# Attention with 16 heads, two at a time: each head's scores in a PSUM bank of its own, and the second head's rotation shared by three engines

## The edit

The scores of head h now lie in bank `BS[h]`, and are formed, reduced and exponentiated head by head: TensorE begins the first head when its two sums are there. VectorE takes four maxima (one for each head and half) where it took two. For the second head, ScalarE adds the bias to q and k (`biased`, behind the exponentials), GpSimd multiplies both by the cosine in one instruction, and VectorE multiplies by the sine from SBUF in two instructions of 64x512 elements; GpSimd adds as before.

```diff
--- before.py
+++ after.py
@@ -1453,17 +1453,19 @@
     turned, crossed = [sb(f"turned{h}", [P, 2, TB]) for h in range(HG)], [sb(f"crossed{h}", [P, 2, TB]) for h in range(HG)]
     qk = [sb(f"qk{i}", [P, HG, 2, TB]) for i in range(2)]
     v = [sb(f"v{i}", [P, NT, GW]) for i in range(2)]
+    biased = sb("biased", [P, 2, TB])
     mx, sm, rec = sb("max", [P, NT, HG]), sb("sum", [P, NT, HG]), sb("rec", [P, NT, HG])
     pr, pT, oT = sb("probs", [P, HG, 3 * P]), sb("probs_turned", [P, HG, 3 * P]), sb("oT", [P, HG, TB])
 
     s_mask = signal("mask_narrowed", 2)
     s_qk, s_v, s_vc = signal("qk", HG), signal("v", 1), signal("v_copied", 1)
-    s_t, s_rope = signal("turn_parts", 6 * HG), signal("turned", 2 * HG)
-    s_s, s_mx, s_neg, s_e = signal("scores", 2), signal("max", 2), signal("neg", 1), signal("exp", 4)
+    s_t, s_rope = signal("turn_parts", 6), signal("turned", 2 * HG)
+    s_b, s_t1, s_c1 = signal("second_head_biased", 2), signal("second_head_turned", 1), signal("second_head_crossed", 2)
+    s_s, s_mx, s_neg, s_e = signal("scores", HG), signal("max", 2 * HG), signal("neg", HG), signal("exp", 4)
     s_rec, s_p, s_pt, s_ptc = signal("rec", 1), signal("probs", 4), signal("probs_turned", HG), signal("probs_copied", HG)
     s_o, s_oc, s_out = signal("o", 1), signal("o_copied", HG), signal("out", 1)
     s_kept, s_bo, s_add = signal("x_kept", 1), signal("bo_added", 1), signal("added", 1)
-    BQK, BV, BS1, BS0, BO, BPT, BOUT = [bank[0], bank[1]], bank[2], bank[3], bank[4], bank[2], [bank[5], bank[6]], bank[7]
+    BQK, BV, BS, BO, BPT, BOUT = [bank[0], bank[1]], bank[2], [bank[3], bank[4]], bank[2], [bank[5], bank[6]], bank[7]
     block = ctx.enter_context(nc.Block())
 
     def heads(ap):
@@ -1473,7 +1475,7 @@
         return pr[:, h, 0:P] if t == 0 else pr[:, h, P:3 * P]
 
     def scores_of(t, h):
-        return heads(BS0[:, 0:HG * P])[:, h, :] if t == 0 else heads(BS1)[:, h, :]
+        return BS[h][:, 0:P] if t == 0 else BS[h][:, P:3 * P]
 
     @block.tensor
     def _(pe):
@@ -1482,8 +1484,10 @@
             if i == 0:
                 pe.wait_ge(landed[0], 16)
                 pe.wait_ge(landed[1], 16)
-            if n >= 1:
-                pe.wait_ge(*s_t.at(n - 1, 6 * (h + 1)))
+            if n >= 1 and h == 0:
+                pe.wait_ge(*s_t.at(n - 1, 6))
+            if n >= 1 and h == 1:
+                pe.wait_ge(*s_b.at(n - 1, 2))
             for m, w in enumerate((wq, wk)):
                 for k in range(2):
                     ins = pe.matmul(BQK[h][:, m * TB:(m + 1) * TB], w[:, k, i * HD2:(i + 1) * HD2], xT[:, k, :], start=(k == 0), stop=(k == 1))
@@ -1505,9 +1509,9 @@
                 pe.wait_ge(*s_mask.at(0, 2))
             else:
                 pe.wait_ge(*s_e.at(n - 1, 4))
-            pe.wait_ge(*s_rope.at(n, 2 * HG))
-            for t in range(NT):
-                for h in range(HG):
+            for h in range(HG):
+                pe.wait_ge(*s_rope.at(n, 2 * (h + 1)))
+                for t in range(NT):
                     s = scores_of(t, h)
                     pe.matmul(s, ident16[:, :], tri16[:, (1 - t) * P:], start=True, stop=False)
                     ins = pe.matmul(s, q[:, h, 0, t * P:(t + 1) * P], q[:, h, 1, 0:(t + 1) * P], start=False, stop=True)
@@ -1570,9 +1574,15 @@
         for n in range(STEPS):
             for h in range(HG):
                 if n >= 2:
-                    pool.wait_ge(*s_s.at(n - 2, 2))
+                    pool.wait_ge(*s_s.at(n - 2, HG))
+                if h == 1:
+                    pool.wait_ge(*s_b.at(n, 2))
+                    pool.tensor_tensor(turned[1][:, :, :], biased[:, :, :], cosT.rearrange("p (m t) -> p m t", m=1).broadcast_to([P, 2, TB]), ALU.mult).then_inc(s_t1.sem, 1)
+                    pool.wait_ge(*s_t1.at(n, 1))
+                    pool.wait_ge(*s_c1.at(n, 2))
                 for m in range(2):
-                    pool.wait_ge(*s_t.at(n, 6 * h + 3 * (m + 1)))
+                    if h == 0:
+                        pool.wait_ge(*s_t.at(n, 3 * (m + 1)))
                     pool.tensor_tensor(qk[n % 2][:, h, m, :], turned[h][:, m, :], crossed[h][:, m, :], ALU.add).then_inc(s_rope.sem, 1)
             if n == 0:
                 pool.wait_ge(*s_kept.at(0, 1))
@@ -1587,11 +1597,11 @@
             act.copy(v[n % 2][:, :, :], BV.rearrange("p (t i) -> p t i", t=NT)).then_inc(s_vc.sem, 1)
 
         def exp(n):
-            act.wait_ge(*s_neg.at(n, 1))
             if n >= 1:
                 act.wait_ge(*s_pt.at(n - 1, HG))
-            for t in range(NT):
-                for h in range(HG):
+            for h in range(HG):
+                act.wait_ge(*s_neg.at(n, h + 1))
+                for t in range(NT):
                     act.activation(probs_of(n, t, h), scores_of(t, h), ACT.Exp, scale=SCALE, bias=mx[:, t, h:h + 1], accum_out=sm[:, t, h:h + 1]).then_inc(s_e.sem, 1)
 
         def copy_probs(n):
@@ -1608,12 +1618,24 @@
             for h in range(HG):
                 act.activation(oT[:, h, :], heads(BO)[:, h, :], ACT.Identity, bias=bv[:, n * HG + h:n * HG + h + 1]).then_inc(s_oc.sem, 1)
 
+        def bias_second(n):
+            i = n * HG + 1
+            act.wait_ge(*s_qk.at(n, HG))
+            if n >= 1:
+                act.wait_ge(*s_t1.at(n - 1, 1))
+                act.wait_ge(*s_c1.at(n - 1, 2))
+            for m, b in enumerate((bq, bk)):
+                act.activation(biased[:, m, :], BQK[1][:, m * TB:(m + 1) * TB], ACT.Identity, bias=b[:, i:i + 1]).then_inc(s_b.sem, 1)
+
         act.preload_act_table_set("exp_and_others")
+        bias_second(0)
         act.copy(ident16[:, :], K["ident"]).then_inc(s_mask.sem, 1)
         act.copy(tri16[:, :], K["causal"]).then_inc(s_mask.sem, 1)
         copy_v(0)
         for n in range(STEPS):
             exp(n)
+            if n < LAST:
+                bias_second(n + 1)
             if n >= 1:
                 copy_v(n)
             copy_probs(n)
@@ -1633,12 +1655,12 @@
                 dve.scalar_tensor_tensor(crossed[h][to, m, :], src[frm, :], b[frm, i:i + 1], sinT[frm, :], ALU.add, ALU.mult).then_inc(s_t.sem, 1)
 
         def maxima(n):
-            dve.wait_ge(*s_s.at(n, 1))
-            dve.tensor_reduce(mx[:, 0, :], heads(BS0[:, 0:HG * P]), AX.X, ALU.max).then_inc(s_mx.sem, 1)
-            dve.wait_ge(*s_s.at(n, 2))
-            dve.tensor_reduce(mx[:, 1, :], heads(BS1), AX.X, ALU.max).then_inc(s_mx.sem, 1)
-            dve.wait_ge(*s_mx.at(n, 2))
-            dve.tensor_scalar(mx[:, :, :], mx[:, :, :], -SCALE, None, ALU.mult).then_inc(s_neg.sem, 1)
+            for h in range(HG):
+                dve.wait_ge(*s_s.at(n, h + 1))
+                for t in range(NT):
+                    dve.tensor_reduce(mx[:, t, h:h + 1], scores_of(t, h), AX.X, ALU.max).then_inc(s_mx.sem, 1)
+                dve.wait_ge(*s_mx.at(n, 2 * (h + 1)))
+                dve.tensor_scalar(mx[:, :, h:h + 1], mx[:, :, h:h + 1], -SCALE, None, ALU.mult).then_inc(s_neg.sem, 1)
 
         def probs(n):
             dve.wait_ge(*s_e.at(n, 4))
@@ -1649,16 +1671,25 @@
                     s = probs_of(n, t, h)
                     dve.tensor_scalar(s, s, rec[:, t, h:h + 1], None, ALU.mult).then_inc(s_p.sem, 1)
 
-        for h in range(HG):
-            for m in range(2):
-                turn(0, h, m)
+        def cross_second(n):
+            dve.wait_ge(*s_b.at(n, 2))
+            if n >= 1:
+                dve.wait_ge(*s_rope.at(n - 1, 2 * HG))
+            for a in range(2):
+                frm, to = slice(a * HALF, (a + 1) * HALF), slice((1 - a) * HALF, (2 - a) * HALF)
+                sin = sinT[frm, :].rearrange("p (m t) -> p m t", m=1).broadcast_to([HALF, 2, TB])
+                dve.tensor_tensor(crossed[1][to, :, :], biased[frm, :, :], sin, ALU.mult).then_inc(s_c1.sem, 1)
+
+        for m in range(2):
+            turn(0, 0, m)
+        cross_second(0)
         for n in range(STEPS):
             maxima(n)
             if n < LAST:
                 turn(n + 1, 0, 0)
             probs(n)
             if n < LAST:
-                turn(n + 1, 0, 1); turn(n + 1, 1, 0); turn(n + 1, 1, 1)
+                turn(n + 1, 0, 1); cross_second(n + 1)
         dve.wait_ge(*s_out.at(LAST, 1))
         dve.wait_ge(*s_bo.at(0, 1))
         dve.tensor_tensor(xres[:, :, :], xres[:, :, :], BOUT.rearrange("p (t d) -> p t d", t=NT), ALU.add).then_inc(s_add.sem, 1)
```

## The program it belongs to

```python
q = (h @ wq + bq).reshape(b, s, H, HD).transpose(0, 2, 1, 3)      # k and v likewise
q = q * cos + _rotate_half(q) * sin                               # k likewise
scores = jnp.einsum('bhqd,bhkd->bhqk', q, k) / math.sqrt(HD)
scores = jnp.where(causal[None, None], scores, jnp.finfo(jnp.float32).min)
probs = jax.nn.softmax(scores.astype(jnp.float32), axis=-1).astype(q.dtype)
out = jnp.einsum('bhqk,bhkd->bhqd', probs, v)
return out.transpose(0, 2, 1, 3).reshape(b, s, H * HD) @ wo + bo
```

## The kernel as it stood

| | us |
|---|---|
| median of 3 runs (lowest, highest) | 581.92 (579.66, 601.97) |
| the profiled execution, its own time | 580.49 |
| its span on the slowest core (all cores) | 578.7 (566.8 to 578.7) |
| first and last rotation of the attention phase (`mha_crossed`) begin at | 436.8, 530.8 |
| one step, from one copy of v (477.07) to the next (489.52) | 12.45 |
| busy in 475 to 488, one step and a little more: PE, DVE, ACT, POOL | 11.38, 9.17, 3.91, 3.17 |

### Profiler output for the unedited kernel

How to read it: one execution, slowest core, us unless ns; L and a number is a source line. 1 busy time by engine, 2 the same in 40 slices (tenths; PEclk the granted TensorE clock), 3 DMA queues, 4 the chain that set the end, 5 groups by cost and what they waited for, 6 DMA issues and landing times. The chain is left out here.

```text
span 578.7 us, 15080 instructions; the slowest of 8 cores (566.8 to 578.7 us)
## 1 busy us (share of the span) xinstructions
PE 500.3 (86%) x6082; PEld 377.6 (65%) x6082; DVE 332.0 (57%) x907; ACT 229.8 (40%) x570; POOL 135.8 (23%) x240
## 2 busy tenths in 40 slices
PE   6659897998989899987979999989969688888895
PEld 4547675766667666664648888864337577777563
DVE  1577888688888888984033222223125677766232
ACT  1636565473847464742222111113532223322421
POOL 1243544235262625351000000001003222222000
PEclk9958899899999999998989999999979899999998
DMA  6720202011020200043006533006950000000000
GB/s 156 227 98 4 84 3 100 6 29 75 3 104 2 102 3 22 3 127 114 1 2 218 200 127 109 1 0 224 316 186 2 0 2 0 2 1 1 0 2 18
DMA packets 24077, 38.70 MB, mean 67 GB/s; under 512 B 4420, under 2 KB 17480, under 8 KB 22344
## 3 DMA queue, kind: packets, MB, share of 16 engines
q1 hardware_dynamic: 24008, 37.73, 20.1%
HBM read 37.46 MB, written 0.26 MB: 65 GB/s over the span
## 5 line engine op out<-in xcount | busy, mean ns | idle before, releaser
L252 POOL TENSOR_TENSOR KQ<-KQ,tot 128x128 f32<-128x128 f32 (+1 forms) x112 | 60.1, 553 | 96.6 <-PE psum L361 72.1
L324 PE MATMUL psum<-xT,w_proj 128*128 128x256 f32 x256 | 67.5, 405 | 4.0 <-DMA w_proj<-in_Wqkvg 4.0
L1174 PE MATMUL psum<-xT,moe_w_in 128*128 128x256 f32 x288 | 64.3, 380 | 0.0
L813 DVE TENSOR_TENSOR KQP<-KQP,tot 128x256 f32<-128x256 f32 x96 | 52.3, 583 | 17.1 <-issue 14.1
L1174 PEld LDWEIGHTS psum<-xT,moe_w_in 128*128 128x128 f32 x288 | 54.4, 190 | 7.9 <-issue 0.7
L59 PE MATMUL psum<-table 128*128 128x384 f32 x122 | 49.3, 534 | 8.3 <-PEq L52 5.7
L324 PEld LDWEIGHTS psum<-xT,w_proj 128*128 128x128 f32 x256 | 47.4, 196 | 11.6 <-issue 4.7
L361 PE MATMUL psum<-KQP,KQ 128*32 128x32 f32 (+2 forms) x1472 | 38.7, 215 | 11.2 <-DVE KQP L813 4.3
L361 PEld LDWEIGHTS psum<-KQP,KQ 128*32 128x32 f32 (+1 forms) x1472 | 29.3, 119 | 29.2 <-DVE near L846 11.5
L1236 DVE TENSOR_TENSOR moe_hid<-moe_th,psum 128x256 f32<-128x256 f32 x32 | 13.4, 421 | 57.9 <-ACT moe_th L1212 57.9
L1576 POOL TENSOR_TENSOR mha_qk<-mha_turned,mha_crossed 128x256 f32<-128x256 f32 x32 | 23.2, 725 | 72.9 <-DVE mha_crossed L1633 72.9
(11 more groups left out here) (281 smaller groups left out, 986.9 us busy)
## 6 DMA issues: line engine op xcount, KB each, us to landing
w_proj<-in_Wqkvg SPq DMA_DIRECT2D x7, 1024.0 KB, 5.8
moe_w_in<-in_moe_gate SPq DMA_DIRECT2D x8, 512.0 KB, 4.5
moe_w_in<-in_moe_up SPq DMA_DIRECT2D x8, 512.0 KB, 6.0
moe_w_down<-in_moe_down SPq DMA_DIRECT2D x8, 512.0 KB, 6.2
w_out<-in_Wo SPq DMA_DIRECT2D x8, 256.0 KB, 3.7
mha_wq<-in_wq SPq DMA_DIRECT2D x1, 2048.0 KB, 9.5
mha_wk<-in_wk SPq DMA_DIRECT2D x1, 2048.0 KB, 15.8
mha_wv<-in_wv SPq DMA_DIRECT2D x1, 2048.0 KB, 22.2
```

The costliest lines, as they stand in the source:

```text
L252: pool.tensor_tensor(k, k, by, ALU.mult).then_inc(s_kr.sem, 1)
L324: ins = pe.matmul(head(bk, e), w_proj[n % 2][:, m, k, e * P:(e + 1) * P], xT[:, k, :], start=(k == 0), stop=(k == 1))
L813: dve.tensor_tensor(kq, kq, by, ALU.mult).then_inc(s_kq.sem, 1)
L1174: ins = pe.matmul(bank[i % IN][:, m * TB:(m + 1) * TB], w_in[s][:, m, k, f * P:(f + 1) * P], xT[:, k, :], start=(k == 0), stop=(k == 1))
```

## Forecast, written ahead of the run

In the attention phase a loop through VectorE, GpSimd and TensorE sets the step of 12.45 us. 0.7 us off each of 7 repeats (5) and 1 at the ends, 6 off 581, gave 575 us, range 568 to 583.

## On the chip

Faster: a run takes 0.66% less time than it did.

| us | before | after |
|---|---|---|
| median of 20 runs | 584.58 | 579.80 |
| ratio of the undisturbed runs, 95% interval | | 0.9934 (0.9908 to 0.996) |
| profiled execution, its own time (span) | 580.49 (578.7) | 578.11 (576.3) |
| one steady step of the attention phase | 12.45 | 12.07 |
| first copy of v to the second (about two steps), the 8 cores | 24.80 to 24.85 | 22.39 to 24.07 |

The account below looks back on a forecast made before the run.

Parts of the forecast that it names:

- A loop through VectorE, GpSimd and TensorE sets the step: Attention phase: no engine is full; a loop through these three engines sets the step of 12.45 us.
- Half the scores leave the path, the first head's being formed in TensorE's idle time: TensorE, attention step: only the second head's scores, about half of 1.9 us, stand ahead of the projections.
- The second head's sums come about as late, GpSimd needing 3.7 to 3.8 us: GpSimd, attention step: sum 0.73, multiplication at most 1.45, two sums 1.45; 3.7 to 3.8 us with hops, before 3.89.
- VectorE's sine products, 1.4 to 2.2 us, hide beside that: VectorE, second head's rotation: two sine products need 1.4 to 2.2 us and hide beside GpSimd's work.
- If GpSimd and VectorE slow one another, or the handover over ScalarE is long, the second head comes 1.5 us later, and the time is 586: Attention loop, alternative case: second head 1.5 us a step later, loop grows by 0.5 and more, 586 us; no own chance.
- The maxima cost 0.5 more and are hidden: VectorE, attention step: the maxima cost 0.5 us more but end before the projection it waits for next.
- The exponentials end 1.5 earlier, and the loop can't use it: Attention step: the exponentials end about 1.5 us earlier, which the loop can't use beyond the other gain.
- 0.7 us a step, 5 in all, 1 at the ends, 6 us off 581: Attention phase estimate: 0.7 us off each of 7 repeats, 5 us, plus 1 us at first and last step together.

## Review

### Why the prediction was wrong in its size

**Main cause of the outcome.** Forming the scores head by head takes 0.95 us out of each step of the attention phase (12.45 to 11.50 when done alone). Splitting the second head's rotation over three engines adds 0.56 (12.45 to 13.01 alone), because VectorE's sine products, with both operands in SBUF, and GpSimd's instructions hold one another up: with one operand read from PSUM instead, a step took 11.22 and not 12.07. What is left is 0.38 us a step (12.07). Seven steps of it and 0.4 us at the end take 3.1 of the phase's 107.7 us. A fall of TensorE's clock that cost 1.7 us on all eight cores before cost nothing on three of them after, so the phase lost 3.0 to 4.7 us; the kernel lost 0.66%, interval 0.4 to 0.9%.

A step splits into three stretches: a, from the end of the first head's rotation on VectorE to the start of the last head's scores (of all scores where they aren't by head); b, from there to the next step's first rotation; c, from there to the end of the first head's rotation.

| kernel | a | b | c | step, us |
|---|---|---|---|---|
| before | 4.04 | 3.68 | 4.73 | 12.45 |
| the whole change | 4.52 | 2.82 | 4.73 | 12.07 |
| scores by head alone | 3.95 | 2.81 | 4.74 | 11.50 |
| three-engine rotation alone | 4.61 | 3.67 | 4.73 | 13.01 |
| whole change, sine products read from PSUM | 3.66 | 2.82 | 4.74 | 11.22 |
| whole change, GpSimd multiplies first | 3.45 | 2.81 | 5.76 | 12.02 |

- *A loop through VectorE, GpSimd and TensorE sets the step.* Right: a, b and c add up to the step in all six kernels.
- *Half the scores leave the path, the first head's being formed in TensorE's idle time.* Right: b fell by 0.86, and a by 0.09 more in the kernel that changed nothing else.
- *The second head's sums come about as late, GpSimd needing 3.7 to 3.8 us.* This is the step that failed. They came at 4.46, counted from the end of the first head's rotation. The sum of 256 columns took 1.23 us beside VectorE's first sine product, not 0.73, and the multiplication of 512 took 1.72 beside the second, not 1.45 at most; the last two sums took 1.40. With VectorE's sine products read from PSUM they took 0.72 and 1.27, so the operands of VectorE made them slow.
- *VectorE's sine products, 1.4 to 2.2 us, hide beside that.* Their size was right (1.82, of which about 0.4 was waiting for GpSimd, as the two took 685 and 1,105 ns; at the 583 ns per 256 columns that the prediction took as its dearer case they would be 2.3 and not 2.2), and they did end before GpSimd. But they slowed GpSimd while they were hidden: 0.85 us of each step is what their operands cost.
- *If GpSimd and VectorE slow one another, or the handover over ScalarE is long, the second head comes 1.5 us later, and the time is 586.* The first mechanism came, at half that size (0.7 to 0.8 over the 3.7 to 3.8 assumed), so it ate part of the gain and not all. It belonged into the sum and not beside it. The second didn't come: ScalarE's copy was ready 2.2 us before the first head's rotation ended.
- *The maxima cost 0.5 more and are hidden.* They took 1.24 us (two pairs of 0.62) instead of 1.11 (0.42 + 0.69), and with both negations (0.50 and 0.17 against 0.17) 0.6 more; c didn't change. *The exponentials end 1.5 earlier, and the loop can't use it.* They ended 7.4 us behind the rotation instead of 8.6, and c stayed 4.73.
- *0.7 us a step, 5 in all, 1 at the ends, 6 us off 581.* Measured 0.38 a step and 0.4 at the end, 3.9 us in the whole. The prediction's own terms, half of 1.9 us of scores and sums 0.1 to 0.2 earlier, add up to more than 1.0 a step; it gives no reason for taking 0.7. So 575 us lies nearer to the outcome than those terms would have put it, and that is luck.

The Trainium skill names this behaviour: by "SBUF — State Buffer", section "Who interferes with whom", VectorE and GpSimd share one pair of SBUF ports, and a VectorE instruction with two SBUF inputs contends with a GpSimd instruction that reads SBUF, the later one waiting for the earlier. The traces agree: the sine product that begins 0.05 us ahead of GpSimd's sum takes 685 ns and the sum 0.5 too long; the next one, behind that sum, takes 1,105. By the same section an instruction with at most one SBUF input, outside the two-port modes, doesn't contend; with the projection read from PSUM VectorE's instructions took 482 to 484 ns and GpSimd's 724 and 1,268 in the mean, which agrees.

What isn't settled: the whole time of the kernel with scores by head alone, of which two usable runs on two chips were had (577.88 and 579.18 us), and why the clock falls earlier on some cores than on others.

### What to carry to other kernels

Before work is handed from VectorE to GpSimd, look at where the operands of what runs beside it lie, in both queues: two VectorE inputs in SBUF beside a GpSimd instruction cost here 0.85 us a step, nearly what taking half the scores off the path had brought (0.95). Reading one operand from PSUM, where it lay anyway, gave it back (a step of 11.22 us instead of 12.07, a kernel at 0.982 of the time before). When a change has two parts, cost each by its own stretch of the loop: here 0.95 gained and 0.56 lost, and the first part alone would have been the better change for the phase (98.4 us against 102.9 where the clock cost nothing in either, and 104.6 where it did). And when the metric is the slowest core of eight, read the gain from the changed phase too: the cores of one run reached this phase up to 21 us apart, more than any change here was worth.

### What the hardware showed that was not expected

- VectorE's tensor-scalar instructions are held up by GpSimd too, with only one tensor in SBUF. A negation of 128x2 took 0.50 us instead of 0.17 beside GpSimd's sums, and a division of 128x256 took 1.35 instead of 0.34 beside its multiplication. The kernel before had it as well: its first division in a step begins 0.10 us behind GpSimd's first sum and takes 0.71 us, the next one of the same shape 0.28. The rows, and the line's shortest/median/longest (274/341/714 ns):

```profile
...
487.73 0.72 POOL L1576 TENSOR_TENSOR mha_qk<-mha_turned,mha_crossed 128x256 f32<-128x256 f32 x1 [5.48 <-DVE mha_crossed L1633]
487.83 1.43 DVE L1650 TENSOR_SCALAR mha_probs<-mha_probs,mha_rec 128x128 f32<-128x128 f32 x4
...
L1650 DVE TENSOR_SCALAR mha_probs<-mha_probs,mha_rec x32: 274/341/714, 448.8 to 537.7; 128x128 f32<-128x128 f32 x16, 128x256 f32<-128x256 f32 x16
...
```

  By the Trainium skill, "SBUF — State Buffer", section "Who interferes with whom", a tensor_scalar can enter a mode that takes the shared ports too, and then contends with GpSimd. The rows agree.
- In the kernel in which TensorE idled longest ahead of the scores, its clock fell most often. With the three-engine rotation alone it idled 2.18 us before the scores, and a step was either 13.01 us or 14.6 to 14.7. On the slowest core, window by window (busy us of PE, PEld, DVE, ACT, POOL, then the granted clock):

```profile
...
460.00:464.00 4.00, 4.00 (x13) 3.03 (x13) 1.29 (x3) 0.55 (x3) 0.00 (x0) 0.50 0.00 0
...
472.00:476.00 4.00, 1.82 (x11) 1.51 (x10) 0.00 (x0) 0.84 (x2) 2.52 (x3) 0.87 0.00 0
476.00:480.00 4.00, 4.00 (x16) 3.20 (x15) 1.28 (x3) 0.86 (x5) 0.00 (x0) 0.71 0.02 4
...
488.00:492.00 4.00, 2.57 (x16) 2.31 (x17) 1.05 (x2) 0.12 (x1) 1.28 (x2) 1.00 0.00 0
...
```

  The clock is at its lower level (0.50, 1.2 GHz) in 460 to 464 and falls again between 472 and 480 (0.87, 0.71), and stays at 1.00 in 488 to 492, behind an idle time of the same length. One fall in a steady step cost 1.7 us, more than four steps' gain of the whole change. With the scores by head alone, and 0.66 us idle ahead of the second head's scores, the clock was 1.00 over 436 to 536 on six of the eight cores, the slowest among them; on the other two it was 0.98, with one fall early in the phase.
- What a fall costs depends on where it comes. In the kernel before, the clock fell on all eight cores 19 to 24.5 us behind the first rotation. On the slowest core TensorE had been busy for 1.22 of the 4 us before it (same columns):

```profile
...
452.00:456.00 4.00, 1.22 (x9) 1.01 (x8) 2.69 (x6) 0.84 (x2) 2.01 (x3) 1.00 0.00 0
456.00:460.00 4.00, 4.00 (x17) 3.27 (x16) 1.28 (x3) 0.90 (x5) 0.00 (x0) 0.64 0.00 0
...
```

  With the whole change it fell at the same place on five cores, and from the first copy of v to the second they took 23.85 to 24.07 us. On two it fell 15.5 to 19 us behind the first rotation, and they took 22.39 and 22.40; on one it didn't fall, and that took 22.40 too. So the early fall cost nothing and the later one about 1.5 to 1.7, which is the whole difference between the phases of 102.9 and 104.6. With the scores by head alone no core had the later fall: the same stretch took 21.25 to 21.27 on all eight cores, with an early fall or without, against 24.84 before. Two steps' gain is 1.9 of these 3.6 us, so by this estimate 1.7 of the 9.3 us that the phase lost there is the clock.
